# Attention block on one core: first context by ScalarE's queue, latent keys sent first, and two pieces of work moved in TensorE's order

## The diff under test

Batch 0's context is loaded from ScalarE's queue instead of between the weights on SyncE's. Its high part is made on ScalarE (was VectorE) and its low part on VectorE (was GpSimd). TensorE's first key products take the two products with the high part for all three units before the one with the low part. The warm-up has 7 products instead of 5. The latent keys of a batch are sent before its context keys; every second query tile is sent by ScalarE. In the second layer the second quad of queries goes ahead of the key turn, and the first weighting goes ahead of combine 5 to 7, with the other engines' orders to match. Some splits of the output weights and of context move by a step.

```diff
-WARM = 5
+WARM = 7
 # SyncE
             for k in range(KC):
                 sp.dma_start(wst[:, 0, k, :], A["wkT"][:, k, :]).then_inc(s_wk[k], 16)
-                sp.dma_start(raw[:, k, :], A["ctxT"][0][:, k, :]).then_inc(s_ctx[k], 16)
...
             sp.wait_ge(s_klat, 16 * 6)
-            for m in range(QTILES):
+            latent_keys(0, 0)
+            for m in range(0, QTILES, 2):
                 sp.wait_ge(s_lat_out, NK + m + 1)
                 for r, h, at, n in blocks_of(m):
                     sp.dma_start(qT[at:at + n, h, :], qst[r:r + n, m, :]).then_inc(s_qT, 16)
...
+                    latent_keys(b + 1, 1 - par)
                     keys(b + 1, 1 - par)
-                    latents(b + 1, 1 - par)
+                    latent_values(b + 1, 1 - par)
 # GpSimd
-            for k in range(KC):
-                low(0, 0, k)
 # ScalarE
-            act.wait_ge(s_ctx[KC - 1], 16)
+            for k in range(KC):
+                act.dma_start(raw[:, k, :], A["ctxT"][0][:, k, :]).then_inc(s_ctx[k], 16)
+            for k in range(KC):
+                act.wait_ge(s_ctx[k], 16)
+                act.copy(hh0[:, k, :], raw[:, k, :]).then_inc(s_ctx_high, 1)
...
                 act.copy(dst, src).then_inc(s_lat_out, 1)
+                if NK <= m < NK + QTILES and (m - NK) % 2:
+                    act.wait_ge(s_klat, 16 * 6)
+                    act.wait_ge(s_lat_out, m + 1)
+                    for r, h, at, n in blocks_of(m - NK):
+                        act.dma_start(qT[at:at + n, h, :], qst[r:r + n, m - NK, :]).then_inc(s_qT, 16)
...
-                    if not more and g == 1:
-                        wox_high(10, 12)
...
                         half_high(1)
-                    if not more and g == 0:
-                        wox_high(8, 10)
+                        wox_high(8, 12)
...
-            for p in range(EARLY, HP):
+            combined_high(EARLY)
+            weighted_high(0)
+            for p in range(EARLY + 1, 9):
                 combined_high(p)
-            weighted_high(0)
-            combined_high(8)
 # VectorE
-                high(0, 0, k)
+                dve.wait_ge(s_ctx_high, k + 1)
+                dve.tensor_tensor(hl0[:, k, :], raw[:, k, :], hh0[:, k, :], ALU.subtract).then_inc(s_ctx_low, 1)
...
             mask(3)
+            weighted_low(0)
             combined_low(5)
             largest(2)
             combined_low(6)
             largest(3)
             combined_low(7)
-            weighted_low(0)
             combined_low(8)
 # TensorE
+            def first_keys():
+
+                for k in range(KC):
+                    pe.wait_ge(s_ctx_high, k + 1)
+                    pe.wait_ge(s_wk_split, k + 1)
+                    for j in range(NK):
+                        c, o = slice(P * j, P * j + P), ps[:, kbank(0, 0, j), :]
+                        pe.matmul(o, wkh[:, k, c], hh0[:, k, :], start=(k == 0), stop=False)
+                        pe.matmul(o, wkl[:, k, c], hh0[:, k, :], start=False, stop=False)
+                    pe.wait_ge(s_ctx_low, k + 1)
+                    for j in range(NK):
+                        c, o = slice(P * j, P * j + P), ps[:, kbank(0, 0, j), :]
+                        mm = pe.matmul(o, wkh[:, k, c], hl0[:, k, :], start=False, stop=(k == KC - 1))
+                        if k == KC - 1:
+                            mm.then_inc(s_projected, 1)
...
             queries(0)
+            queries(1)
             turn_keys()
-            for q in range(1, 5):
+            for q in range(2, 5):
                 queries(q)
...
             latent_scores(1)
+            weighted(0)
             for p in range(EARLY + 1, HP):
                 combine(p)
-            weighted(0)
             combine(8)
             combine(9)
-            combine(10)
             pe.wait_ge(s_weighted_low, 4)
             product(0, 0, 0, 4)
+            combine(10)
+            product(0, 0, 4, 6)
             combine(11)
-            product(0, 0, 4, HP)
+            product(0, 0, 6, HP)
             combine(12)
```

More of the change, by code:

```diff
@@ L344, in keys, with latent_keys @@
                                      bits(kst[r:r + n, :, j, :])).then_inc(s_keys, 16)
-            def latents(b, par):
+            def latent_keys(b, par):
                 for half in range(2):
@@ L350, in latents, with latent_values @@
                                  bits(klat[:, half, :, bass.ds(S * b, S)])).then_inc(s_keys, 16)
-                if is_first(b):
-                    sp.wait_ge(s_vlat, 16 * TT)
-                    sp.wait_ge(s_zeroed, 4)
+            def latent_values(b, par):
                 sp.dma_start(vv[par][0:S, NV, :], vlat[bass.ds(S * b, S), :]).then_inc(s_values_lat, 16)
@@ L369, in _ @@
                 sp.dma_start(vlat[P * t:P * t + P, :], vlst[:, t, :]).then_inc(s_vlat, 16)
-            latents(0, 0)
+            sp.wait_ge(s_vlat, 16 * TT)
+            sp.wait_ge(s_zeroed, 4)
+            latent_values(0, 0)
             context(2)
@@ L722, in _ @@
             query_lat(0)
+            absorbed_high(3)
+            query_lat(1)
             key_out()
-            absorbed_high(3)
-            for q in range(1, 5):
+            for q in range(2, 5):
                 query_lat(q)
@@ L883, in batch @@
                     if ahead:
-                        if first and g != 1:
-                            high(b + 2, par, (0, 0, 2, 3)[g])
+                        if first and g > 1:
+                            high(b + 2, par, g)
                         if not first and g in (1, 3):
@@ L895, in batch @@
                     dve.tensor_scalar(pr[:], pr[:], ri[:, g:g + 1], None, ALU.mult).then_inc(s_probs, 1)
+                    if ahead and first and g == 0:
+                        high(b + 2, par, 0)
                     if more and g == 0:
@@ L1039, in _ @@
             rope(0)
+            absorbed_low(3)
+            rope(1)
             dve.wait_ge(s_keyT_out, 1)
             dve.stream_shuffle(kpT[:, 2], kpT[:, 1], PARTNER).then_inc(s_key_partner, 1)
-            absorbed_low(3)
-            for q in range(1, 5):
+            for q in range(2, 5):
                 rope(q)
@@ L1109, in project @@
                     u, k = step // KC, step % KC
-                    if is_first(b) and u < NK:
-                        u, k = step % NK, step // NK
                     bank = kbank(b, par, u) if u < NK else vbank(b, par, u - NK)
-                    if is_first(b) and u == 0:
-                        pe.wait_ge(s_ctx_low, k + 1)
-                        pe.wait_ge(s_wk_split, k + 1)
                     if not is_first(b) and step < KC:
@@ L1148, in _ @@
                 pe.matmul(ps[:, B_PT, 0:TOK], kpT[:, 0, 0:P], kpT[:, 0, :], start=True, stop=True)
-            project(0, 0, 0, (NU - 1) * KC)
+            first_keys()
+            project(0, 0, NK * KC, (NU - 1) * KC)
             pe.wait_ge(s_const, 16 * 7)
```

## The computation

```python
# 1: cross attention of the 32 latents of a batch to 512 context rows + its own 32 rows
hidden = concat([context, layernorm(x)], axis=1)          # 544 keys
q = layernorm(x) @ Wq.T; k = hidden @ Wk.T; v = hidden @ Wv.T   # 16 heads, 4 KV heads, width 96
x = x + (softmax(q k^T / sqrt(96)) v) @ Wo.T
# 2: latent attention (32 heads, 128 + 64 rotated, latent ranks 192 and 64), causal over the 32-row axis
x = x + mla(layernorm(x))
# 3: a 512 x 512 product with bias
x = x + layernorm(x) @ weight.T + bias
```

## Baseline

| what | value |
|---|---|
| time, median of 3 runs | 385.33 us (379.66 to 387.13) |
| the profiled execution's own time | 381.03 us |
| span of the profile | 378.9 us |
| TensorE matmul busy | 351.9 us (93%) |
| VectorE busy | 244.6 us (65%) |
| ScalarE busy | 118.8 us (31%) |
| GpSimd busy | 97.7 us (26%) |
| granted TensorE clock, mean | 0.995 |
| chain that ended last: TensorE, VectorE, transfers | 70%, 18%, 4% |

### Its profile

The page is one execution under the profiler, slowest core; times in us unless marked ns, Lnnn a source line. Parts: engine busy times, 40 slices in busy tenths (PEclk is TensorE's granted clock), DMA queues, the critical chain, the costliest instruction groups (busy, mean ns, idle before and its releaser), DMA issues.

```text
span 378.9 us, 6450 instructions
## 1 busy us (share of the span) xinstructions
PE 351.9 (93%) x2366; PEld 300.2 (79%) x2366; DVE 244.6 (65%) x578; ACT 118.8 (31%) x247; POOL 97.7 (26%) x84
## 2 busy tenths in 40 slices
PE   7999978889999999999999999798999799869995
PEld 5799967788999998898898988797777795526583
DVE  4964356757765757847757676444676757894446
ACT  0432222132232222222243234642325424362310
POOL 4754711221131131211301546753000000321000
PEclk9999998999999999999999999999999999999999
DMA  7998344620540631531571589989949300610001
GB/s 231 385 260 194 86 130 135 170 90 24 138 138 30 159 124 50 132 111 55 126 224 56 128 294 350 183 296 403 290 156 413 144 2 2 231 48 0 2 0 55
DMA packets 29337, 57.25 MB, mean 151 GB/s; under 512 B 9600, under 2 KB 13312, under 8 KB 28032
## 3 DMA queue, kind: packets, MB, share of 16 engines
q1 hardware_dynamic: 28304, 56.50, 48.4%
q10 hardware_dynamic: 1008, 0.41, 0.4%
HBM read 37.11 MB, written 4.06 MB: 109 GB/s over the span
## 4 chain that ended last, share of the span: by engine, by line
PE 70%; DVE 18%; DMA 4%; issue 3%; ACT 2%; SPq 2%; POOL 1%; DVEq 0%; ACTq 0%
PE ps L1103 45%; PE ps L1212 7%; DVE pr L895 4%; PE ps L1231 4%; PE ps L1362 3%; DVE small L874 3%; DMA kt<-klat 2%; PE ps L1214 2%; PE ps L1271 1%; PE ps L1344 1%; DVE outT L859 1%; DMA wst<-in_wkT 1%; PE ps L1289 1%; POOL wvl L464 1%; DVE wkl L803 1%
## 5 line engine op out<-in xcount | busy, mean ns | idle before, releaser
L451 POOL TENSOR_TENSOR hl<-raw,hh 128x512 fp32r<-128x512 f32 x28 | 36.0, 1285 | 132.6 <-DVE hh L782 132.6
L639 ACT COPY pt<-ps 128x512 f32<-128x512 f32 x32 | 18.7, 585 | 93.2 <-PE ps L1214 90.9
L1103 PE MATMUL ps<-wvh,hh 128*128 128x384 f32 x128 | 44.1, 344 | 1.3 <-ACT v L591 1.2
L1103 PE MATMUL ps<-wvl,hh 128*128 128x384 f32 x128 | 43.0, 336 | 0.0
L1103 PE MATMUL ps<-wvh,hl 128*128 128x384 f32 x128 | 42.9, 335 | 0.0
L1103 PE MATMUL ps<-hh,wkh 128*128 128x512 f32 x96 | 38.7, 403 | 1.7 <-POOL hl L451 1.2
L913 DVE COPY pt<-ps 32x128 f32<-32x128 f32 x32 | 8.9, 278 | 48.2 <-PE ps L1214 48.2
L1103 PE MATMUL ps<-hh,wkl 128*128 128x512 f32 x96 | 37.8, 393 | 0.0
L1103 PE MATMUL ps<-hl,wkh 128*128 128x512 f32 x96 | 37.7, 393 | 0.0
L1103 PE MATMUL ps<-kt,qc 96*128 96x272 f32 x192 | 32.7, 307 | 5.1 <-DMA kt<-klat 5.1
L620 ACT ACTIVATE pr<-ps,small 128x544 f32<-128x544 f32 x32 | 22.9, 715 | 38.2 <-DVE small L875 38.2
(11 more groups left out here) (197 smaller groups left out, 762.8 us busy)
## 6 DMA issues: line engine op xcount, KB each, us to landing
raw<-in_ctxT SPq DMA_DIRECT2D x32, 256.0 KB, 4.3
wo<-in_wob SPq DMA_DIRECT2D x4, 2048.0 KB, 7.8
kt<-kst SPq DMA_DIRECT2D x16, 384.0 KB, 3.9
kt<-kst SPq DMA_DIRECT2D x16, 256.0 KB, 3.9
wq<-in_wqT SPq DMA_DIRECT2D x3, 1024.0 KB, 13.3
woxr<-in_woxT SPq DMA_DIRECT2D x3, 1024.0 KB, 9.3
wqb<-in_wqbn SPq DMA_DIRECT2D x1, 3072.0 KB, 10.2
kt<-kst SPq DMA_DIRECT2D x16, 128.0 KB, 3.6
```

Source lines behind the costliest of these rows:

```text
L451: pool.tensor_tensor(hl[par][:, k, :], raw[:, k, :], hh[par][:, k, :], ALU.subtract).then_inc(s_ctx_low, 1)
L639: act.copy(pt[:], ps[:, B_PT, :]).then_inc(s_probsT, 1)
L1103: mm = pe.matmul(o, w, m, start=first and i == 0, stop=last and i == 2)
```

## Measured

Faster: a run takes 1.5% less time than it did.

| | before | changed |
|---|---|---|
| time, median | 382.95 us (379.66 to 387.13, 4 runs) | 375.9 us (373.37 to 376.63, 4 runs) |
| profiled execution | 381.03 us, span 378.9 us | 376.63 us, span 374.8 us |
| TensorE busy | 351.9 us | 352.8 us |
| VectorE, ScalarE busy | 244.6, 118.8 us | 240.7, 120.9 us |

The ratio of the times is 0.9848 (95% interval 0.9803 to 0.9893): the kernel became 1.5% faster. The forecast was 379.3 us, range 374.5 to 383.5, against the 385.33 us that were known then, a ratio of 0.984. The interval of the ratio is a gain of 4.1 to 7.5 us, 5.8 us in the middle.

The account below looks back on a forecast made before the run. TensorE, busy for 93% of the span, was taken as the bound, so its idle time sets the gain. The terms 2 + 1.5 + 1.3 + 0 + 0.7 + 0.5 = 6.0 us gave 379.3 us, range 374.5 to 383.5.

Parts of the forecast that it names:

- The first scores: Batch 0's wait for latent keys: keys issued earlier and queries sent by two engines were to gain about 2 us.
- The last batch: Wait for latent keys before the last batch's first scores: 1.5 of 2.8 us gained, larger key transfers following.
- The small reorderings: Small changes of order in batch 0 and batch 7, counted together as 0.5 us gained.
- The key turn: Second layer: second quad of queries ahead of the key turn fills TensorE's 1.3 us wait for kp.
- The weighting stage: VectorE stays the limit, its 2.39 us of low parts only move; 3.8 us waits for wc mostly stay: 0 counted.
- The start: First key products: 0.7 us gained from gaps closed within the stretch, though more warm-up starts the products later.
- my slower rival: ScalarE's wait and transfers between bank-freeing copies stall latent projections 4 us; late low parts 3 more; about 388 us; slower-by-over-2% chance 0.05.
- The warm-up: Before the first product: two more warm-up products at 4.64/5 us each would take 1.9 us and start products later.

## Looking back

### Why the prediction was right in the sum, and where its terms were off

The main cause of the gain is the first scores of the first layer, the products of batch 0's queries and keys. Before, TensorE stood 2.8 us for the latent keys ahead of them, and then ran them at a granted clock of 0.50, in 1.70 us; after the change they follow at once and take 0.92 us. Their maximum comes 3.7 us sooner, of a span that shrank by 4.1 us. With all queries sent by SyncE again, most of this was lost: the maximum came 0.6 us sooner than before, and the ratio to the kernel before was 0.9956 instead of 0.9848.

- The first scores. I counted 2 us, from the wait alone. In the profiles it was 3.7 us, of which 2.8 are the wait and 0.8 the scores at half clock behind it; 0.6 us are lost again in batch 0, where the context split waits 0.8 us for a raw context transfer that stands behind the latent values in SyncE's queue, and TensorE waits 1.6 us for the keys' split after it (read from the trace; no run undid it). I had listed the two causes (keys sent first, queries sent by two engines) with the second as an aid; without it the first gave little. With all queries sent by SyncE, 24 transfers took 15.3 us to issue, and TensorE waited 3.0 us for the queries. Whether two senders alone, with the keys still behind, would give the most of it was not run.
- The last batch. I counted 1.5 us of a wait of 2.3 (the 2.8 was the longest of the two waits, and belonged to the first). The wait fell from 2.3 to 0.7 us, and the stretch between the two weighted sums (products of softmax and values) around it became 1.35 us shorter. With the latent keys behind the context keys again, the wait was 1.9 us and the ratio 0.9926. Another 0.8 us came from the moved splits of the output weights, which I had only among the small reorderings: with two of them back in front of a softmax, two weighted sums of the last batch were 6.03 us apart, as before (6.02), instead of 5.19.
- The small reorderings. I counted 0.5 us in batch 0 and the last batch; they were the 0.6 us lost in the one and the 0.8 us gained in the other.
- The key turn. 1.3 us counted, 1.4 us measured, from the first product of the second layer to the first latent scores (29.65 and 29.64 us in the two profiles before, 28.28 and 28.29 us in the two after). No run undid it alone.
- The weighting stage, from the second latent scores to the second weighting. I counted 0, with VectorE as the limit whatever the order. In the pair of profiles the stage lost 2.7 us (21.0 to 23.7 us), because behind TensorE's gap of about 2 us the clock stayed at 1.00 in the profile before and fell to 0.50 in the one after. But that is the luck of the pair: with the old order the clock stayed up in one of three profiles (21.0 us; 22.4 and 22.6 with the fall), and with the new one it fell in all eight without added products (21.8 to 23.7 us, median 22.5). With the gap filled by products that nothing uses, the clock stayed at 1.00 and the stage took 21.8 us. So no difference between the orders was measured: with the old weighting order put back alone the ratio was 0.9832 (0.9748 to 0.9917), which leaves about 3 us open either way. My reason, "VectorE stays the limit", did not hold: with the two splits that TensorE needs ahead of the weighting's low parts, and the other engines' orders to match, the stage took 19.4 us with the same work on VectorE, at full clock, and the ratio was 0.9771. The limit was the order, not VectorE's load.
- The start. I counted 0.7 us, with the two added warm-up products making the first product later by up to 1.9 us. The turn of the normalised latents came 1.3 us sooner in the changed kernel's profile, and none of it was left when the last latent unit was copied out. ScalarE, which copies each unit out of its bank, waited for the placed latent keys before its first query transfer, until 36.7 us; TensorE ran out of banks and stood 1.0 us. With the old start put back, the turn came 1.5 us later and the last unit only 0.3 us later. With ScalarE's transfers beginning later, the stretch from the turn to the last unit took 28.7 us instead of 30.0, and in a kernel with three edits more it took 28.7 us too, from a turn at 22.28 us, where ScalarE's early wait had made it 30.1 from a turn at 22.17. That is the mechanism of my slower rival, at 1.3 us instead of the 4 us I gave it.
- The warm-up. My price of 0.93 us for each was right in some runs only: the seven took from 4.84 to 6.28 us in nine profiles, and the first key product started at 6.1 to 6.5 us in five of them and at 7.2 to 7.3 us in four, with its data there at about 6.0. With five it started at 6.1 to 6.2 us in the two profiles that have the rest of the new start, but in one of these the next key products ran 0.42 us apart instead of 0.23. The Trainium skill, "TensorE: Matmul & The Clock Gate", in Part 1 on the clock gate, says that the number of slow products at a kernel's start differs from run to run; the durations here agree, 4.84 to 6.28 us for the same 14 instructions, though the granted clock reads 1.00 in all of them.

The terms that were mis-sized are thus the start, 0.7 us counted and none left, and the first scores, 2 us counted and 3.7 measured. That the sum of 6.0 us stands so near the 5.8 us by the ratio (0.0152 of 382.95 us) is partly luck, since these two errors have opposite signs. The pair of profiles gave 4.1 us: 6.8 us up to the second latent scores, less the 2.7 us of the weighting stage, where a profile of before without the fall of the clock is compared with one of after with it.

### What to carry to other kernels

Where a wait is for several arrivals, take the next one down into account before counting its gain: the latent keys sent early were worth little until the queries came from two queues as well. An engine that both empties the banks of the matmuls and issues transfers should reach a transfer's wait only when it is already met. When a stage looks bound by a busy engine, see first whether what the next engine needs stands behind work that can wait: the same splits in another order took 19.4 us, where the stage had taken 21.8 to 23.7 us.

### What the runs showed of the hardware that was not expected

- A gap of about 2 us on TensorE is followed by a granted clock of 0.50 in some executions and not in others of the same order: the same 1.9 us gap in the old weighting order left 1.00 in one profile and was followed by 0.50 in two. Two profiles of the kernel before so took 21.0 and 22.4 us for the same stage, with no change of the program.
- With such a gap filled by products that nothing uses the clock stayed at 1.00, and the stage took 21.8 us instead of 23.7. What the fall itself costs varies: in another profile it fell behind the same gap, and the stage took 21.8 us too.
- In the warm-up the granted clock reads 1.00, but the same 14 instructions took 4.84 us in one profile and 6.28 us in another; and with five warm-up products the key products behind them ran 0.42 to 0.43 us apart at first in two profiles of five, 0.23 us in the others, also at a reading of 1.00. Why is not settled.
- SyncE took about 0.65 us for each of the 24 small query transfers it issued in a row (15.3 to 16.2 us in all). With ScalarE issuing every second tile, SyncE's twelve took 9.6 us, and the last of all was issued by 49.3 us instead of 53.8.
